# Attention scores of two heads on a diagonal key tile: both causal masks added behind both scores

## What was changed

On a diagonal key tile PE now issues head 0's score, head 1's score, head 0's mask, head 1's mask; before it was score, mask, score, mask. `b_st` is raised by the masks as before, in the same order and as often. Units without a mask keep their order. No product, load, transfer or buffer is added or removed, and the other engines' programs stay as they were.

```diff
                     last = pe.matmul(ps[:, score_bank(v, e), 0:width], k_st[par][0:98, h, j * P:(j + 1) * P],
                                      q_st[par][0:98, h, q0:q0 + width], start=True, stop=P * j != q0)
-                    if P * j == q0:
-                        last = pe.matmul(ps[:, score_bank(v, e), 0:P], identb[:, :], future[:, :],
-                                         start=False, stop=True)
-                    last.then_inc(b_st, 1)
+                    if P * j != q0:
+                        last.then_inc(b_st, 1)
+                if P * j == q0:
+                    for e in range(2):
+                        pe.matmul(ps[:, score_bank(v, e), 0:P], identb[:, :], future[:, :],
+                                  start=False, stop=True).then_inc(b_st, 1)
```

## What the kernel has to compute

```python
scores = jnp.einsum('bqhd,bkhd->bhqk', q, k) * scale
bias = slopes[:, None, None] * rel[None, :, :]          # rel = key position - query position
causal = pos[None, :] <= pos[:, None]
scores = jnp.where(causal[None, None], scores + bias[None], jnp.finfo(scores.dtype).min)
attn = jax.nn.softmax(scores, axis=-1)
out = jnp.einsum('bhqk,bkhd->bqhd', attn, v).reshape(B, S, H)
```

## Where the time went without the edit

| | |
|---|---|
| time before, median of 3 runs | 906.85 us (901.68, 906.85, 911.57) |
| span of the profiled execution, first to last instruction | 914.7 us |
| attention stage in it | about 178 to 572 us, 394 us |
| PE busy in the whole span | 796.6 us (87%) |
| ACT busy | 390.8 us (43%) |
| DVE busy | 472.7 us (52%) |
| PE, masks (line 1640) | 256 of them, 58.3 us busy |
| PE, scores (line 1637) | 384 of them, 126.4 us busy |

### One profiled run, no edit

How to read it: one execution, slowest core, us unless ns; L and a number is a source line. 1 busy time by engine, 2 the same in 40 slices (tenths; PEclk the granted TensorE clock), 3 DMA queues, 4 the chain that set the end, 5 groups by cost and what they waited for, 6 DMA issues and landing times. The chain is left out here.

```text
span 914.7 us, 15457 instructions
## 1 busy us (share of the span) xinstructions
PE 796.6 (87%) x4660; PEld 487.6 (53%) x4674; DVE 472.7 (52%) x1161; ACT 390.8 (43%) x714; POOL 239.6 (26%) x202
## 2 busy tenths in 40 slices
PE   4999999679999999999999998769697759999874
PEld 3877876434444444444444433355555647776642
DVE  5544437546455646565556224374747326645066
ACT  5222221136556565656465728244545625344011
POOL 4700022414223232222213011224341540000660
PEclk9999999889999999999999999889898879999987
DMA  9999966454443444434254223342541338983364
GB/s 287 258 280 277 358 169 217 129 125 93 95 94 96 94 96 93 94 85 104 61 126 127 72 87 105 111 139 87 206 156 47 110 81 202 283 215 101 102 211 163
DMA packets 108877, 133.34 MB, mean 146 GB/s; under 512 B 51920, under 2 KB 70992, under 8 KB 107792
## 3 DMA queue, kind: packets, MB, share of 16 engines
q1 hardware_dynamic: 86832, 106.84, 41.9%
q0 software_dynamic: 15728, 19.73, 9.8%
q10 hardware_dynamic: 6256, 6.03, 2.0%
HBM read 84.54 MB, written 50.59 MB: 148 GB/s over the span
## 5 line engine op out<-in xcount | busy, mean ns | idle before, releaser
L972 ACT ACTIVATE probs<-ps,key_bias 128x512 f32<-128x512 f32 (+3 forms) x384 | 201.6, 578 | 161.3 <-PE ps L1640 111.5
L1171 DVE CUSTOM_DVE_ANT_0 ps<-ps,alibi 128x1024 f32<-128x1024 f32 (+7 forms) x256 | 190.9, 779 | 149.0 <-PE ps L1571 145.0
L826 POOL TENSOR_SCALAR alibi<-rel_b,slp 128x1024 f32<-128x1024 f32 x32 | 91.2, 2851 | 317.7 <-DVE rowmax L1171 228.2
L1657 PE MATMUL ps<-probs,ones 128*32 128x512 f32 (+3 forms) x768 | 164.9, 504 | 0.0
L1657 PE MATMUL ps<-probs,v_st 128*32 128x512 f32 (+3 forms) x768 | 164.9, 504 | 0.0
L1571 PE MATMUL ps<-k_st,q_st 96*128 96x512 f32 (+3 forms) x384 | 113.8, 387 | 22.1 <-DVE rowmax L1171 13.8
L1637 PE MATMUL ps<-q_st,k_st 98*128 98x512 f32 (+3 forms) x384 | 126.4, 395 | 7.4 <-ACT probs L972 3.6
L1571 PEld LDWEIGHTS ps<-k_st,q_st 96*128 96x128 f32 x384 | 63.6, 192 | 114.2 <-DVE rowmax L1171 83.2
L1637 PEld LDWEIGHTS ps<-q_st,k_st 98*128 98x128 f32 x384 | 72.0, 196 | 44.9 <-ACT probs L972 31.3
L1780 PE MATMUL ps<-xsT,w13r 128*128 128x256 bf16 (+1 forms) x552 | 67.8, 280 | 10.1 <-DMA xsT<-rows_by_expert 10.1
L1780 PEld LDWEIGHTS ps<-xsT,w13r 128*128 (+1 forms) x552 | 58.0, 108 | 22.3 <-issue 11.7
(11 more groups left out here) (181 smaller groups left out, 1189.6 us busy)
## 6 DMA issues: line engine op xcount, KB each, us to landing
qk_split<-qk_out SPq DMA_DIRECT2D x32, 512.0 KB, 8.5
q_st<-qk_split SPq DMA_DIRECT2D x48, 256.0 KB, 4.5
k_st<-qk_split SPq DMA_DIRECT2D x48, 256.0 KB, 6.5
results_by_tile<-ro ACTq DMA_DIRECT2D x23, 256.0 KB, 4.3
w13r<-in_w POOLq DMA_DIRECT2D x16, 352.0 KB, 34.4
x_a<-in_x SPq DMA_DIRECT2D x4, 1024.0 KB, 8.4
v_rows<-v_out SPq DMA_DIRECT2D x16, 256.0 KB, 3.9
v_st<-v_rows SPq DMA_DIRECT2D x16, 256.0 KB, 7.1
```

What stands on the lines that cost most here:

```text
L826: pool.tensor_scalar(alibi[h % 2][:, :], rel_b[:, :], slp[par][:, h:h + 1], None, ALU.mult).then_inc(b_alibi, 1)
L972: act.activation(probs[:, v % 3, e, 0:width], ps[:, score_bank(v, e), 0:width], ACT.Exp, bias=key_bias[par][:, 2 * pair + e, j - 4 * qc + ...
L1171: dve.tensor_tensor_reduce(scores, scores, alibi[h % 2][:, S - width:S], 1.0, -3e38, ALU.add, ALU.max, rowmax[:, h, i:i + 1]).then_inc(b_m ...
L1657: last = pe.matmul(ps[row:row + HD, 6 + g % 2, q0 - CH * qc:CH], lhsT, probs[:, v % 3, e, 0:width], start=j == 0, stop=j == 4 * qc + 3, ti ...
```

## On the chip

The kernel now needs 0.79% less time.

Sixteen runs of each kernel give 899.75 us for the median after (897.67 to 904.16) and 907.11 for before (901.68 to 912.76). The ratio is 0.9921, with a 95% interval of 0.9903 to 0.9939: 7.2 us less, between 5.5 and 8.8. That is inside the range and within one per cent, as forecast, but more than the 3.3 us of the sum.

The account below looks back on a forecast made before the run. PE sets the pace, busy 47 of a step's 49 us. A step: - 0.60 (units) + 0.10 (place 23) + 0.03 (places 0 and 1) = - 0.47; seven steps - 3.3, so 906.85 - 3.3 = 903.5 us, range 898 to 910.

Parts of the forecast that it names:

- distances at place 12: PE's start distances between score, score, mask, mask and values on a 512-query diagonal tile: 0.70 us together, before 0.76.
- nine wide units: Places 8 to 10, 12 to 14 and 20 to 22, 256 to 512 queries: each saves 0.06 us a step.
- three narrow units: Places 3, 11 and 15, 128 queries: each saves 0.02 us a step, since 0.04 of the load stays open.
- place 23: Turn of a step, where PE waits for ACT's exponentials: the later mask shows in full, 0.10 us lost a step.
- places 0 and 1: Start of a step: PE 0.11 us later, hidden by place 1's maximum in half the turns; + 0.03 on average.
- The open load: Head 1's key load, 0.08 us of it uncovered behind head 0's 128-column mask; hidden behind a score in the new order.
- the rival's sign: Rival that the second load stays open behind a score: head 1's score still takes 0.32 us; 910.3 us, chance 0.06.
- The turn: Places 23, 0 and 1, where later exponentials delay PE: + 0.10 and on average + 0.03 us a step.
- The sign of being wrong: In the trace after, PE waiting for ACT at places other than 23, 0 and 1 would show the forecast wrong.
- Masks dear: Rival: second mask follows the first no sooner than 0.16 us, each of 12 units pays 0.10 more; 912.0 us, chance 0.06.
- All of it counts: Rival: the turn of the step loses nothing and the last step gains too; 6.4 us saved, 900.4, chance 0.10.
- The clock, two falls fewer: Rival: two fewer steps with PE's low clock, each costing 1.5 us; 900.5 us, chance 0.08.

Follow-up runs that it names:

- x7: Kernel before plus a product of identity and zeros, as wide as the unit, behind head 0's mask; 914.12 us in one run, 7.9 over before's median.
- x1: Changed kernel with places 23, 0 and 1 of each step put back to score, mask, score, mask; 899.27 us, ratio 0.9927 to the kernel before.
- x2: Kernel before with both masks behind both scores only at places 23, 0 and 1; 905.55 us against 905.43, ratio 0.9990.
- x6: The changed kernel, unaltered, run again in another set; seven runs, median 899.99 us, ratio 0.9923 to the kernel before.

## Review

### Why the prediction was right, and where its size was off

| step of the forecast | forecast | measured |
|---|---|---|
| distances at place 12 | 0.24, 0.24, 0.06, 0.16 | 0.242, 0.240, 0.068, 0.149 |
| nine wide units, each | - 0.06 | - 0.070 to - 0.083, together - 0.69 |
| three narrow units, each | - 0.02 | - 0.017 to - 0.022, together - 0.06 |
| place 23 | + 0.10 | + 0.116 (odd steps) |
| places 0 and 1 | + 0.03 on average | + 0.07 on average |
| a step | - 0.47 | about - 0.60 |
| seven steps | - 3.3 us | about - 4.2 us |
| whole kernel | - 3.3 us | - 7.2 us (- 5.5 to - 8.8) |

Units and places are compared by the distance from a first score to the next place's first score, medians over steps 1 to 6 of the two first profiles; places 23 and 1 are taken in the odd steps. Places 16 and 17 add another - 0.02.

**The open load.** Head 1's load now begins with head 0's score and is hidden. The x7 kernel shows it from the other side: put a longer product ahead of the same load in the old order, and the load is hidden too. A second score that still took 0.32 was the rival's sign, and 910.3 its time; neither came. By the Trainium skill's TensorE: Matmul & The Clock Gate, Part 3, a load overlaps a running matmul only where their row groups differ. The trace disagrees: all key loads use the same 98 rows, and after has 0.24 from score to score at place 12.

How long the product ahead must be is shown by the narrower units. Place 14 of step 2, 256 queries wide, after:

```profile
308.89 0.40 PE L1637 MATMUL ps<-q_st,k_st 98*128 98x256 f32 x2
309.13 0.28 PE L1643 MATMUL ps<-future,identb 128*128 128x128 bf16 x2
...
308.66 0.43 PEld L1637 LDWEIGHTS ps<-q_st,k_st 98*128 98x128 f32 x2
```

The two scores take 0.24 together, 0.12 each, so the load of head 1, 0.19 long and begun with the first of them, is hidden behind a product that is shorter than it. At 128 queries a score takes half of that, 0.06, but 0.115 to 0.119 pass from head 1's score to head 0's mask: near 0.055 stays open, where the prediction had 0.04. In the old order head 1's mask stands 0.36 behind the start of its load, and the score takes 0.24 of it. From these three an estimate follows: a score can run some 0.12 us after its load began, before the load's row ends.

**The wide units** are the mis-sized term of the steps: 0.076 on average, where the sum had 0.06. The two masks stand 0.068 apart, between the bounds of 0.04 and 0.116 and close to the middle; what was missed lies behind them. The values come 0.149 behind the last mask instead of 0.162, which makes 0.067 saved inside the unit at place 12, and another 0.007 come from the values and maxima behind, to 0.074 in that step. Nine such units make 0.15 a step more than forecast.

**The turn.** Place 23 went as forecast, by the exponentials' delay. At places 0 and 1 the forecast had the maxima hide the delay in half of the turns, and they do: place 1 keeps its 2.65 us there. In the other half it takes 2.58 instead of 2.31 to 2.34, 0.26 more by the first profiles' odd steps, and place 0 gives 0.07 back. The forecast saw only the values of unit 0 come 0.11 late; it missed that the wait which moved ahead of head 0's mask is not covered at place 1. The key load there is idle for 0.26, and masks and values queue behind it, as the six new waits there say. The whole turn costs 0.19 (0.12 + 0.07); x1 and x2 give it from steps' lengths, 0.20 from the one kernel and 0.17 from the other. The sign of being wrong, waits for ACT at other places than 23, 0 and 1, did not come in these steps.

**The rivals.** Masks dear: no, 0.068 is below the 0.10 from which it decides. All of it counts (900.4): near in time to what was measured, but not in its way, since the turn does lose and the last step shows no gain. The clock, two falls fewer (900.5): as near in time, but the profiles count as many falls after as before, so it is not shown; what the single runs say of it stands below.

**What stays open.** The order gives about 4.2 us in the steps where the changed rows stand; the runs say 7.2. The 3 us between, 1.3 to 4.6 by the interval of the first set and 0.1 to 5.3 by that of x6's set, were not found. So the time fell inside the range because the ends had been set for the scatter of single runs, not because the sum was right about the whole kernel: there it gave less than half. Filling the gap takes the falls away, and with them about 2 us from before's time, but after falls as often. One reading of the runs narrows it, without naming a cause: the lowest run is 901.7 before and 897.7 after, in x6's set (sixteen runs and seven) 902.2 and 898.1, so 4.0 and 4.1 apart, as the steps are; the medians lie 5.4 and 4.0 above the lowest run for before, 2.1 and 1.9 for after. So the rest seems to sit in what makes single runs longer than the best, which is less for after.

The granted clock of the single runs points the same way. A mean clock c over a span S means about 2 x (1 - c) x S at the lower of the two levels: 84.6 us on average in the 45 runs of before in the sets of x1 and x6, 81.6 in the 23 runs of after. The three profiled executions of after have a clock of 0.951, 0.949 and 0.949, which makes 88.0, 92.5 and 92.1, so they are among its runs with the most low clock, and their five falls do not tell how often it falls in a usual run. A line through both kernels' runs gives 0.26 us of time for each us at the lower level, and at equal time there after is 4.6 us faster (3.5 to 5.6). That is an estimate over sets which were not run together, and within x6's set alone the low clock of the two differs by no more than chance. But it fits what the steps say: some 4.2 to 4.6 us for the order, under 1 us for the clock, and a rest that scatter between sets could make. With seven profiles of the two kernels, whose last step and later stages scatter from 387 to 398 us, it could not be shown where.

### What to carry to other kernels

A weight load can hide behind the product ahead of it if that product is long enough: here products of 256 columns and more (0.11 us and up) hid an fp32 load of 0.19 to 0.20, and products of 128 columns did not. Order the products so that the long one, not a 128-column correction, stands in front of the next load, and look for two like products with different start distances to find such a place. When a product is moved ahead, its wait moves too: look at the places where the loop turns, since there the consumer has no slack, and where another engine hides the delay in only every second turn. A sum over one stage may hold while the time of the whole kernel moves by nearly twice as much; where single runs scatter by 5 us, compare their lowest and their granted clocks as well as their medians before looking for a second mechanism.

### What the runs showed of the hardware that had not been expected

In the steps with maxima the clock fell to half at one place alone, place 8, each time for 3.4 us behind a gap of 1.1 us in PE's work, and not in every step, though every step has the gap: 10 times in the 49 steps of seven profiles of the two kernels. With four products in the gap it fell in none of 28 steps. A key load of 0.19 us was hidden behind a score of 0.12 us on the same rows (place 14). A product's record can start while the one ahead is far from done (0.03 us behind a product of 512 columns in x7), so a stretch between two products that do wait says more than one start. And the first profile of before has 398.3 us from the last step's first score to the end, where the other profiles of these kernels have 387 to 394: 914.7 of span was an execution 10 us longer than its like in stages that the change does not touch, so the forecast did well not to take its length for the kernel's.
